# SyncE fetches 128 item rows by register, and lookups move ahead of the third layers

## What was changed

Two things change. First, the item rows of the last tile (tile 15) are no longer gathered by GpSimd. A new 512-byte load on ScalarE's queue brings the tile's item ids onto one partition; VectorE clamps them in two small operations ahead of its other work; SyncE loads 16 of them at a time into registers and issues one transfer per row, 128 in all, each with its row number in a register. The transposes and the factorization machine of group 8 wait for these too. Second, TensorE's order: lookups stand ahead of layer 3 instead of behind it; the lookup of group 8 moves from group 6 to the end of group 5; the filler ahead of the transposes stands in groups 4 to 6 instead of 5 to 8. VectorE's and ScalarE's copies of group 8's lookup move with it.

```diff
--- before.py
+++ after.py
@@ -60,6 +60,10 @@
 
 STARTS = [sum(SIZES[:g]) for g in range(len(SIZES))]
 GROUPS = len(SIZES)
+LAST_TILE = TILES - 1
+
+ROW_LOADS = [2 * n - (g == GROUPS - 1) for g, n in enumerate(SIZES)]
+LOADED = 16
 
 FLAG_GROUP = 4
 
@@ -102,7 +106,10 @@
 EARLY = 20
 FILL_FIRST = 4
 FILL_THIRD = 2
-FILL_FROM = 5
+
+LAST_PAIR = GROUPS - 3
+FILL_FROM = 4
+FILL_TO = 6
 FILL_ROWS = 2
 S_SHIFT = PAIR * P
 S_COLS = S_SHIFT + 1
@@ -112,7 +119,7 @@
 RECS = 2 * NF + OFFSET[1]
 
 
-def rec_kernel(nc, row_ids, slots, spread, ints, facts, user_rec, item_rec, tables, weights, out):
+def rec_kernel(nc, row_ids, last_ids, slots, spread, ints, facts, user_rec, item_rec, tables, weights, out):
     fp32, bf16, fp16, i32 = mybir.dt.float32, mybir.dt.bfloat16, mybir.dt.float16, mybir.dt.int32
     ALU = mybir.AluOpType
     ACT = mybir.ActivationFunctionType
@@ -148,6 +155,9 @@
 
         rq2 = sb("rq2", [P, 2, TILES])
         ridx = sb("ridx", [P, 2, TILES], i32)
+        last_sb = sb("last_sb", [1, P], i32)
+        lastq = sb("lastq", [1, P], fp32)
+        lastx = sb("lastx", [1, P], i32)
         pq = sb("pq", [P, NFEAT, TILES])
         idx = sb("idx", [P, NFEAT, TILES], i32)
         wrap = sb("wrap", [P, NFEAT, TILES])
@@ -252,7 +262,10 @@
         tab_in = sem("tab_in")
         w_in = sem("w_in")
         dve_done = sem("dve_done")
+        last_in = sem("last_in")
         idx_ready = sem("idx_ready")
+        last_ready = sem("last_ready")
+        last_rows_in = sem("last_rows_in")
         s16_ready = sem("s16_ready")
         spread_done = sem("spread_done")
         hot_even = sem("hot_even")
@@ -296,6 +309,14 @@
             sp.dma_start(slot_sb[:, :], slots).then_inc(slot_in, 16)
             sp.dma_start(emap[:, :, :, :], spread).then_inc(emap_in, 16)
             sp.dma_start(ids[:, :, :], ints).then_inc(ints_in, 16)
+            sp.wait_ge(last_ready, 1)
+            for p in range(0, P, LOADED):
+                _, rows = nc.values_load_multi_w_load_instructions(
+                    lastx[0:1, p:p + LOADED], engines=[mybir.EngineType.SP], min_val=0, max_val=RECS - 1,
+                    skip_runtime_bounds_check_because="VectorE clamps the numbers")
+                for i, row in enumerate(rows):
+                    sp.dma_start(Z[p + i:p + i + 1, LAST_TILE, COL_ITEM:COL_ITEM + REC],
+                                 item_rec[bass.ds(row, 1), :]).then_inc(last_rows_in, 16)
             sp.wait_ge(y_ready, 1)
             sp.dma_start(out.rearrange("(p t) -> p t", t=TILES), y[:, :]).then_inc(out_done, 16)
             sp.wait_ge(out_done, 16)
@@ -311,6 +332,8 @@
             for g in range(GROUPS):
                 for t in range(STARTS[g], STARTS[g] + SIZES[g]):
                     for f, table, at in ((0, user_rec, 0), (1, item_rec, COL_ITEM)):
+                        if t == LAST_TILE and f == 1:
+                            continue
                         if t == 0 and f == 0:
                             pool.wait_ge(idx_ready, 1)
                         pool.indirect_dma_start(
@@ -335,6 +358,7 @@
         def _(act):
             act.dma_start(cst[:, :], facts).then_inc(facts_in, 16)
             act.dma_start(tab[:, :], tables).then_inc(tab_in, 16)
+            act.dma_start(last_sb[:, :], last_ids).then_inc(last_in, 16)
             act.dma_start(w_sb[:, :], weights).then_inc(w_in, 16)
             act.wait_ge(facts_in, 16)
             nc.scalar.copy(Z[:, :, COL_PRICE], pr[:, :]).then_inc(zprice_ready, 1)
@@ -402,8 +426,10 @@
                 if g == 0:
                     one_hot(15)
                 h2_relu(g)
-                if g + 2 < GROUPS:
+                if g + 2 < GROUPS and g != LAST_PAIR:
                     small_features(g + 2)
+                if g == LAST_PAIR - 1:
+                    small_features(GROUPS - 1)
             h3_relu(GROUPS - 1)
 
         @block.vector
@@ -425,6 +451,13 @@
             m = mark(nc.vector.tensor_scalar(rq2[:, :, :], rid_sb[:, :, :], float(ID_SHIFT), 0.0, ALU.add, ALU.max))
             dve.wait_ge(dve_done, m)
             nc.vector.tensor_scalar(ridx[:, :, :], rq2[:, :, :], float(RECS - 1), None, ALU.min).then_inc(idx_ready, 1)
+
+            def last_numbers():
+                dve.wait_ge(last_in, 16)
+                m = mark(nc.vector.tensor_scalar(lastq[:, :], last_sb[:, :], float(ID_SHIFT), 0.0, ALU.add, ALU.max))
+                dve.wait_ge(dve_done, m)
+                nc.vector.tensor_scalar(lastx[:, :], lastq[:, :], float(RECS - 1), None, ALU.min)\
+                  .then_inc(last_ready, 1)
 
             def price_terms():
 
@@ -581,7 +614,9 @@
                 dve.wait_ge(brand_ready, 2 * (groups[-1] + 1))
                 dve.wait_ge(small_ready, 2 * (groups[-1] + 1))
                 for g in groups:
-                    dve.wait_ge(rows_in[g], SIZES[g] * 2 * 16)
+                    dve.wait_ge(rows_in[g], ROW_LOADS[g] * 16)
+                    if g == GROUPS - 1:
+                        dve.wait_ge(last_rows_in, P * 16)
                 pair = Z[:, ts, :].rearrange("p t (f c) -> p t f c", f=2)[:, :, :, 0:MACH]
                 m = mark(nc.vector.tensor_tensor(terms[:, ts, TERM_ROWS:TERM_SUM, :], pair,
                                                  kept[:, ts, :].unsqueeze(3).to_broadcast([P, n, 2, MACH]), ALU.mult))
@@ -600,6 +635,7 @@
                 return mark(nc.vector.scalar_tensor_tensor(out=fm[:, ts], in0=sq[:, ts], scalar=0.5,
                                                            in1=terms[:, ts, TERM_SUM, E], op0=ALU.mult, op1=ALU.add))
 
+            last_numbers()
             slot_numbers()
             remainder(0, tab)
             one_hot(0)
@@ -621,8 +657,10 @@
             for g in range(1, GROUPS):
                 if g >= SHARED:
                     h1b(g)
-                if g + 2 < GROUPS:
+                if g + 2 < GROUPS and g != LAST_PAIR:
                     brand_block(g + 2)
+                if g == LAST_PAIR - 1:
+                    brand_block(GROUPS - 1)
                 if g == 1:
                     m = weights_of_rows(compared)
                     dve.wait_ge(dve_done, m)
@@ -728,7 +766,9 @@
             def transposes(g):
                 pe.wait_ge(brand_ready, 2 * (g + 1))
                 pe.wait_ge(small_ready, 2 * (g + 1))
-                pe.wait_ge(rows_in[g], SIZES[g] * 2 * 16)
+                pe.wait_ge(rows_in[g], ROW_LOADS[g] * 16)
+                if g == GROUPS - 1:
+                    pe.wait_ge(last_rows_in, P * 16)
                 if g == 0:
                     hot_tiles(IDS_LAST[5])
                 if g >= 1:
@@ -807,7 +847,7 @@
             keep_busy(psX, FILL_FIRST)
             for g in range(GROUPS):
                 ahead = g + 2
-                if g >= FILL_FROM:
+                if FILL_FROM <= g <= FILL_TO:
                     hot_tiles(TILES)
                     keep_busy(psId, FILL_ROWS)
                 transposes(g)
@@ -817,10 +857,10 @@
                 if g == 1:
                     hot_tiles(IDS_LAST[4])
                     keep_busy(psH3, FILL_THIRD)
+                if ahead < GROUPS and g != LAST_PAIR:
+                    lookups(ahead, 0)
                 if g >= 1:
                     layer3(g - 1)
-                if ahead < GROUPS:
-                    lookups(ahead, 0)
                 layer1(g)
                 if g == 0:
                     spread_ids(14)
@@ -828,6 +868,8 @@
                     layer4(g - 1)
                 if ahead < GROUPS and SIZES[ahead] == PAIR:
                     lookups(ahead, 1)
+                if g == LAST_PAIR - 1:
+                    lookups(GROUPS - 1, 0)
                 layer2(g)
                 if g == 0:
                     spread_ids(15)
@@ -946,6 +988,7 @@
         slots[row, S_SHIFT] = BLOCK_SHIFT if SLOTS[s][0] == BRAND else 0
     return {
         "row_ids": np.ascontiguousarray(ints[:, 0:2]),
+        "last_ids": np.ascontiguousarray(ints[:, 1, LAST_TILE][None]),
         "slots": slots,
         "spread": spread_map(),
         "ints": ints,
```

## The computation

```python
ids = [user_id, item_id, age, gender, city, category, brand, hour, device]
feat = jnp.zeros((b, NUM_FEATURES))              # one-hot of all nine ids, and price / 1000
logit_dense = feat @ w_dense + b_dense
square_of_sum = jnp.square(feat @ fm_v)
sum_of_square = jnp.square(feat) @ jnp.square(fm_v)
logit_fm = 0.5 * jnp.sum(square_of_sum - sum_of_square, axis=1)
embs = [t[i[:, 0]] for t, i in zip(tables, ids)]
deep_in = jnp.concatenate(embs + [price], axis=1)  # 101 columns in the kernel, the brand's in four masked places
h = jax.nn.relu(deep_in @ W1 + b1)               # 256
h = jax.nn.relu(h @ W2 + b2)                     # 128
h = jax.nn.relu(h @ W3 + b3)                     # 64
logit_deep = (h @ Wo + bo)[:, 0]
return logit_dense + logit_fm + logit_deep
```

## Baseline

| what | before |
|---|---|
| median time | 55.84 us |
| the profiled execution, its own time | 55.53 us |
| span of the profiled execution | 53.6 us |
| TensorE busy | 46.0 us (86%) |
| VectorE busy | 34.1 us (64%) |
| ScalarE busy | 24.2 us (45%) |
| GpSimd busy | 31.5 us (59%) |
| one gather on GpSimd, 128 rows | 0.96 us busy, 2.9 to 3.2 us to landing |
| issues of the four loads on SyncE | 0.38 to 0.43 us each |
| first operation on the slot numbers (VectorE L464) | starts at 4.35 us, waits for its load |
| filler at the start (`EARLY`, TensorE) | 1.19 to 7.52 us |

### One profiled run, no edit

One profiled execution on the slowest core, in us unless ns is written; L12 is line 12 of the kernel. 1 busy time (PEld: TensorE's weight loads), 2 busy tenths in 40 slices (PEclk: granted clock), 3 DMA queues, 4 the chain that ended last, 5 costly groups with the idle time before them and its releaser, 6 DMA issues.

```text
span 53.6 us, 1221 instructions
## 1 busy us (share of the span) xinstructions
PE 46.0 (86%) x430; PEld 32.8 (61%) x430; DVE 34.1 (64%) x121; ACT 24.2 (45%) x70; POOL 31.5 (59%) x39
## 2 busy tenths in 40 slices
PE   1999989999999969969969969999966999999320
PEld 0333448896678539939949948948724964857120
DVE  2027989999927999940797798600597098386510
ACT  0473308954973384073173263355343417463400
POOL 4057777777777777777777777777777750000000
PEclk9999999999999999999999999999999999999996
DMA  0499413132122312223232132221321122000000
GB/s 0 78 260 371 38 10 15 10 16 24 16 11 15 13 13 19 13 13 27 17 13 13 11 18 17 13 13 13 25 13 13 13 13 13 0 0 0 0 6 6
DMA packets 2182, 1.60 MB, mean 30 GB/s; under 512 B 1024, under 2 KB 1920, under 8 KB 2176
## 3 DMA queue, kind: packets, MB, share of 16 engines
q0 software_dynamic: 1024, 0.54, 18.8%
q1 hardware_dynamic: 720, 0.49, 3.7%
q10 hardware_dynamic: 432, 0.49, 2.7%
HBM read 1.51 MB, written 0.01 MB: 28 GB/s over the span
## 4 chain that ended last, share of the span: by engine, by line
POOL 45%; PE 18%; issue 17%; DMA 9%; POOLq 4%; ACT 1%; DVE 1%
POOL Z L316 45%; DMA Z<-item_rec,ridx 5%; PE psH L749 4%; DMA rid_sb<-row_ids 3%; POOLq L121 3%; PE psH L772 3%; PE psH L759 3%; PE psH L780 2%; PE psH L761 2%; PE psId L786 2%; PE psX L737 1%; POOLq L322 1%; ACT h L365 1%; PE psF L718 1%; ACT h L371 1%
## 5 line engine op out<-in xcount | busy, mean ns | idle before, releaser
L316 POOL DMA_INDIRECT Z<-user_rec,ridx x16 | 15.4, 960 | 6.4 <-issue 4.6
L316 POOL DMA_INDIRECT Z<-item_rec,ridx x16 | 15.4, 964 | 4.9 <-issue 4.9
L574 DVE TENSOR_SCALAR h<-psH,facts_sb 128x256 f32<-128x256 f32 (+1 forms) x8 | 3.6, 451 | 9.1 <-PE psH L749 9.1
L749 PE MATMUL psH<-XT,w_sb 101*128 101x256 f32 (+1 forms) x36 | 9.2, 377 | 0.0
L365 ACT ACTIVATE h<-psH,facts_sb 128x256 f32<-128x256 f32 (+1 forms) x9 | 4.0, 450 | 10.2 <-PE psH L761 10.2
L786 PE MATMUL psX<-still 128*128 128x512 bf16 x24 | 7.4, 471 | 1.2 <-DVE still L423 1.2
L718 PE MATMUL psF<-part,hot 125*128 125x100 bf16 x96 | 7.2, 208 | 0.0
L360 ACT ACTIVATE h<-psH,facts_sb 128x256 f32<-128x256 f32 (+1 forms) x10 | 4.5, 453 | 4.7 <-PE psH L749 4.5
L749 PEld LDWEIGHTS psH<-XT,w_sb 101*128 101x128 f32 x36 | 5.8, 190 | 0.8 <-issue 0.4
L718 PEld LDWEIGHTS psF<-part,hot 125*128 125x128 bf16 x96 | 5.1, 100 | 1.4 <-issue 0.9
L759 PE MATMUL psH<-h,w_sb 128*128 128x256 f32 (+1 forms) x18 | 5.6, 395 | 0.4
(11 more groups left out here) (87 smaller groups left out, 68.4 us busy)
## 6 DMA issues: line engine op xcount, KB each, us to landing
w_sb<-weights ACTq DMA_DIRECT2D x1, 288.0 KB, 4.2
emap<-spread SPq DMA_DIRECT2D x1, 256.0 KB, 3.9
Z<-user_rec,ridx POOLq DMA_INDIRECT x16, 3.2
Z<-item_rec,ridx POOLq DMA_INDIRECT x16, 2.9
tab<-tables ACTq DMA_DIRECT2D x1, 153.0 KB, 3.4
slot_sb<-slots SPq DMA_DIRECT2D x1, 128.5 KB, 3.2
ids<-ints SPq DMA_DIRECT2D x1, 72.0 KB, 3.9
facts_sb<-facts ACTq DMA_DIRECT2D x1, 35.0 KB, 2.0
```

The lines of the kernel that those rows point to most:

```text
L316: pool.indirect_dma_start(out=Z[:, t, at:at + REC], out_offset=None, in_=table, in_offset=bass.IndirectOffsetOnAxis(ap=ridx[:, f, t:t + 1] ...
L749: nc.tensor.matmul(psH1[c][:, 0:SIZES[g] * P], w1s[:, c * P:(c + 1) * P], XT[:, tokens(g)], start=True, stop=True).then_inc(h1_done, 1)
```

## Expected

It took GpSimd's gathers to bound the kernel up to group 6, then a chain of layers and evictions to the end. Taking the lookup out of group 6 gave 55.84 - 0.35 = 55.5 us, range 54.7 to 60.5 us.

## On the chip

New time over old: 1.437, so slower.

The changed kernel took 80.19 us in the median (80.11 to 80.43, four executions) against 55.83 us: slower, by a ratio of 1.437 (95% interval 1.431 to 1.444).

What follows compares the result with a forecast made beforehand.

Steps and rivals of the forecast that it cites:

- the price of a row: On SyncE, one row was thought to cost less than a transfer on 128 partitions, under 0.32 us; no row showed it.
- The way to a slower kernel: SyncE at 0.35 us a row lands the rows near 52.5 us, last group 5 us late: about 61 us; slower chance 0.31.
- the last gather gains nothing: On GpSimd, removing tile 15's gather gains nothing by itself, since its rows are used only at 47.24 us.
- the lookup's move out of group 6: On TensorE, layer 1 of group 6 can start near 41.6 us, not 41.95: 0.35 us won, carried through groups 7 and 8.
- dropping the filler ahead of groups 7 and 8: On TensorE, this gains nothing, as these fillers cover waits for the second layer's eviction.
- waits of 0.44 us ahead of the middle groups' third layers: On TensorE, lookups cover these waits for ScalarE, some 1.7 us in groups 1 to 4, lost again waiting for rows.
- The gathers: On GpSimd, those up to tile 13 stay where they are, so group 6 should still start near 40.6 us.

## Review

### Why the prediction was wrong

**The main cause.** SyncE needs 0.50 us for each row whose number sits in a register, and it does all 128 one after the other: from 4.67 to 68.54 us, while the rows were used at 47.24 us before. TensorE waited 22.21 us for them. With the 128 transfers taken out again and the new order kept, the kernel took 55.30 us, a ratio of 0.996 to the one before; with 64 rows by SyncE it took the same, with 96 rows 64.24 us. The cost begins where SyncE's last row misses the turn of the last group and is then 0.48 us for each further row.

**The step that failed: the price of a row.** The prediction bet that one row costs SyncE less than a transfer on 128 partitions, and less than the 0.32 us at which 128 rows come in ahead of their use. It said that no row showed it. The bet on the transfer alone held: with constant row numbers the 128 transfers took 0.30 us each and ended at 43.32 us, in time, and the one execution undisturbed by the clock took 55.19 us. What it left out of the price is the register. The transfer is 0.23 us, the two register instructions and gaps behind it 0.18 us, and the load of 16 registers 1.23 us, 0.08 us a row: 0.49 us, to which some rare longer gaps add up to 0.50 us.

The way to a slower kernel that the prediction named, a last group that waits for SyncE's rows, is what happened. It was sized too small: at 61 us from 0.35 us a row, with the register loads named only in passing ("more with the register loads"). From the first register load at 4.67 us, 128 rows of 0.50 us and 1.2 us for the landing give 69.9 us for the start of the last group, and it started at 69.71 us.

The section "Issuing engines are not separate DMA queues" in the page "DMA: Bandwidth & Descriptors" of the Trainium skill says that the sequencer's time to initiate a transfer is usually small against the transfer itself. For one row the trace agrees (0.23 us to issue, 1.16 us for the last row to land). But SyncE issued the rows one after the other, with the register work between them, and 128 of them add up to 63.9 us.

**Left out: the clock after the wait.** The prediction's sum for a slower kernel kept the tail after the last group's rows as it was. In 22 us without work TensorE's granted clock fell from 1.00 to 0.50, of its two levels 2.4 and 1.2 GHz the lower, and stayed there to the end; the last group's way to the end took 8.29 instead of 6.36 us. With filler matmuls in the wait the clock stayed at 1.00 and the tail was 6.41 us. The Trainium skill puts it so in "TensorE: Matmul & The Clock Gate", Part 1: "the default state is throttled, and activity releases the throttle". The trace agrees: 0.50 after the idle stretch, 1.00 with activity in it.

**Right: the last gather gains nothing.** The prediction said that removing GpSimd's gather of tile 15 wins nothing, since its rows are used late. With that gather back on GpSimd and the new order kept, the last group started at 46.73 us and waited for no rows.

**Right in kind, too large: the order.** The prediction gave the lookup's move out of group 6 0.35 us, counted from layer 1's start in the chain of waits, 41.95 us. In TensorE's timeline this layer started at 41.79 us, as its first matmul overlaps with the lookup. With the order alone it started at 41.73 us, 0.06 us earlier, because the transposes ahead of it started 0.13 us later. The prediction also held that dropping the filler ahead of groups 7 and 8 gains nothing; without it layer 1 of group 8 started 0.18 us earlier, so part of the small gain arose there. The span was 0.2 us shorter, and the measured ratio, 0.996 with an interval from 0.992 to 1.000, doesn't clear the noise. That the waits of 0.44 us ahead of the middle groups' third layers vanish and that this gain ends in a wait for gathered rows came as said: in the changed kernel they are gone, and TensorE waits 1.59 us for the rows of group 5. The gathers were not left in place, though: that of tile 13 was issued 0.73 us later in the changed kernel, and group 6 started at 41.34 instead of 40.61 us. Why they slipped is not settled; with 96 rows by SyncE that gather was issued at 37.53 us, and at 37.48 us before the change. In the changed kernel the 22 us of waiting hide it.

### What to carry to other kernels

Work handed to an engine that idles is free only while count times price ends before its deadline: price one unit with everything that must run in order, here the register load, the register arithmetic and the transfer, and not the transfer alone. A wait that long is paid twice, as TensorE came out of these 22 us at half its clock. When a change joins a small gain (an order) to a large risk (a new serial loop), time the parts apart, because here the order alone kept the time, and the loop on top of it lost 24 us.

### What the hardware showed that was not expected

A transfer of one row of 132 bytes occupies SyncE for 0.23 us, against 0.38 to 0.43 us for the loads on 128 partitions before. That the number of partitions makes the difference is not shown: the load of 512 bytes of ids onto one partition occupied ScalarE's queue for 0.54 us, longer than the larger loads beside it (0.35 to 0.46 us). A load of 16 registers takes 1.17 to 1.28 us, 0.077 us a register. The section "Latency and other measured facts" of the Trainium skill's "DMA: Bandwidth & Descriptors" puts a floor of some 600 ns under a `tensor_load`, the operation that the trace records here; the trace agrees in that every one of the eight lies above it, and none was of one register alone. Taking the register out, loads and arithmetic, lowers a row from 0.50 to 0.30 us, so two fifths of the price were the address and not the transfer.

In three of the eight traces TensorE's granted clock fell from 1.00 to 0.50 near 12 us. In these three TensorE had stood idle for 0.68 to 1.18 us ahead of its first one-hot matmuls near 8 us, because the filler at the start ended before their input was ready; in the five others this idle time was 0.32 us at most. That it brings the fall about is not shown: no run lengthened that filler, and the wait of 1.59 us ahead of group 5 in the changed kernel left the clock at 1.00.
